# Block-wise input layout and eighteen warm-up products in a four-layer graph network kernel

**Trace summary.** One profiled execution on the slowest core, in us unless ns is written; L12 is line 12 of the kernel. 1 busy time (PEld: TensorE's weight loads), 2 busy tenths in 40 slices (PEclk: granted clock), 3 DMA queues, 4 the chain that ended last, 5 costly groups with the idle time before them and its releaser, 6 DMA issues.

```text
span 134.5 us, 2770 instructions; the slowest of 8 cores (130.5 to 134.5 us)
## 1 busy us (share of the span) xinstructions
PE 122.4 (91%) x801; PEld 106.3 (79%) x801; DVE 111.0 (83%) x405; ACT 89.1 (66%) x319; POOL 63.6 (47%) x95
## 2 busy tenths in 40 slices
PE   6939999999979879989999999999999899999960
PEld 5519899999968868969999999989887677578630
DVE  1244819999999999988999878957989999999673
ACT  3234010999979892598735644569678999878970
POOL 3012304335448384467474376983896326344220
PEclk9999999999999999999999999999999999999998
DMA  4889981000000000000000000000000000000323
GB/s 105 90 227 335 338 329 59 7 2 0 0 5 0 0 0 0 5 0 2 0 0 7 2 0 0 5 0 0 2 0 0 5 0 0 0 0 10 117 78 117
DMA packets 4257, 6.22 MB, mean 46 GB/s; under 512 B 657, under 2 KB 2705, under 8 KB 4114
## 3 DMA queue, kind: packets, MB, share of 16 engines
q1 hardware_dynamic: 3952, 6.03, 15.0%
q10 hardware_dynamic: 290, 0.01, 0.1%
HBM read 4.99 MB, written 1.05 MB: 45 GB/s over the span
## 4 chain that ended last, share of the span: by engine, by line
PE 55%; DVE 22%; ACT 7%; DMA 6%; issue 4%; POOL 3%; SPq 1%; DVEq 0%; ACTq 0%
PE ps L458 44%; DMA w_in<-in_w 6%; DVE scratch L1239 3%; PE ps L558 3%; PE ps L641 2%; ACT val L1003 2%; DVE work L1361 2%; DVE nmax L1351 2%; PE ps L582 2%; DVE work L1344 2%; ACT work L990 1%; ACT work L1019 1%; POOL rstd L331 1%; DVE work L1444 1%; PE ps L591 1%
## 5 line engine op out<-in xcount | busy, mean ns | idle before, releaser
L331 POOL TENSOR_TENSOR rstd<-mv,minus_half 128x1 f32<-128x1 f32 x32 | 19.5, 615 | 28.2 <-DVE mv L1314 27.8
L458 PE MATMUL ps<-w_s,split 128*128 128x260 f32 (+1 forms) x192 | 28.3, 299 | 0.0
L458 PEld LDWEIGHTS ps<-w_s,split 128*128 128x128 f32 x192 | 25.4, 198 | 0.3
L458 PE MATMUL ps<-val,work 128*128 128x256 f32 x64 | 17.9, 387 | 0.5 <-issue 0.3
L1307 DVE BATCH_NORM_STATS2 stats<-res 128x6 f32<-128x256 f32 x32 | 13.1, 416 | 4.8 <-DMA res<-in_x 3.1
L458 PE MATMUL ps<-w_in,hTf 128*128 128x258 f32 x64 | 16.2, 387 | 0.4 <-ACT hTf L952 0.4
L355 POOL TENSOR_SCALAR work<-work,rden 128x128 f32<-128x128 f32 x24 | 9.1, 382 | 14.7 <-DVE rden L1410 14.5
L349 POOL TENSOR_TENSOR split<-work,split 128x512 fp32r<-128x512 f32 x8 | 10.8, 1348 | 7.5 <-DVE split L1381 7.5
L966 ACT ACTIVATE work<-work,nmax 128x128 f32<-128x128 f32 x32 | 12.6, 418 | 1.9 <-DVE nmax L1351 1.9
L458 PEld LDWEIGHTS ps<-w_in,hTf 128*128 128x128 f32 x64 | 11.4, 190 | 2.4 <-issue 0.8
L337 POOL TENSOR_TENSOR work<-work,rden 128x512 f32<-128x512 f32 x8 | 8.7, 1086 | 8.3 <-DVE rden L1356 8.3
(11 more groups left out here) (111 smaller groups left out, 306.5 us busy)
## 6 DMA issues: line engine op xcount, KB each, us to landing
w_in<-in_w SPq DMA_DIRECT2D x4, 256.0 KB, 9.2
res<-in_x SPq DMA_DIRECT2D x4, 256.0 KB, 7.2
rows_s<-in_rows SPq DMA_DIRECT2D x1, 1024.0 KB, 11.0
out<-res SPq DMA_DIRECT2D x8, 128.0 KB, 1.7
adj_s<-in_adj SPq DMA_DIRECT2D x2, 256.0 KB, 8.4
w_in<-in_w SPq DMA_DIRECT2D x1, 512.0 KB, 9.2
wl_in<-in_wl SPq DMA_DIRECT2D x1, 256.0 KB, 7.5
alt_in<-in_alt SPq DMA_DIRECT2D x1, 256.0 KB, 9.2
```

The lines of the kernel that those rows point to most:

```text
L331: nc.gpsimd.tensor_tensor(rstd[:, p, g:g + 1], mv[:, p, g, 1:2], minus_half[:, :], ALU.pow)\
L458: return nc.tensor.matmul(out_, lhsT, rhs, start=start, stop=stop)
```

**Timings so far.**

| | before |
|---|---|
| median of 3 runs | 136.15 us (135.52 to 136.66) |
| profiled execution, own time | 136.28 us |
| span of its slowest core (5) | 134.5 us |
| spans of cores 0 to 7 | 134.0, 132.1, 130.5, 134.0, 132.1, 134.5, 130.6, 133.5 us |
| busy on core 5: TensorE / VectorE / ScalarE / GpSimd | 122.4 / 111.0 / 89.1 / 63.6 us |
| busy VectorE, core 0, 20 to 30 us and 30 to 60 us | 10.00 us and 29.66 us |
| loads of x and adj, each | 256 KB, 7.2 us and 8.4 us to landing |

**Reference program.**

```python
h = relu(layernorm(x)); x = x + L0(adj, h)   # GAT, 4 heads of 128, W1 (256x512), then W2 (512x256)
h = relu(layernorm(x)); x = x + L1(h, adj)   # bilinear scores, masked softmax, elu
h = relu(layernorm(x)); x = x + L2(h, adj)   # additive scores, softmax cut to the top 16, elu
h = relu(layernorm(x)); x = x + L3(h, adj)   # additive scores, softmax, elu
```

**Change tried.**

`WARM_UP` goes from 7 to 18. The host lays x out as 4 blocks (one for each pair) of 128 nodes x 2 graphs x 256, and adj as 2 blocks of 128 nodes x 4 graphs x 128, so that each load reads one contiguous block of DRAM. Before, the rows of a load (2 KB for a partition) lay 8 KB apart for x and 4 KB apart for adj. What lands in SBUF, and where, is as before.

```diff
-WARM_UP = 7
+WARM_UP = 18
...
             def load_x(p):
-                sp.dma_start(res[0][:, p, :, :], x[:, p * G:(p + 1) * G, :]).then_inc(sem(f"x_in{p}"), 16)
+                sp.dma_start(res[0][:, p, :, :], x[p]).then_inc(sem(f"x_in{p}"), 16)
 
             def load_adj(half):
                 pairs = slice(half * G, (half + 1) * G)
-                graphs = slice(half * G * G, (half + 1) * G * G)
-                sp.dma_start(adj_s[:, pairs, :, :].rearrange("p q g n -> p (q g) n"), adj[:, graphs, :]).then_inc(sem(f"adj_in{half}"), 16)
+                sp.dma_start(adj_s[:, pairs, :, :].rearrange("p q g n -> p (q g) n"), adj[half]).then_inc(sem(f"adj_in{half}"), 16)
...
-    def nodes_first(a):
-        return np.asarray(a).transpose(1, 0, 2)
-
-    split = {"x": x, "adj": adj}
+    def nodes_first(a, graphs):
+
+        m = np.asarray(a)
+        return m.reshape(-1, graphs, NODES, m.shape[2]).transpose(0, 2, 1, 3)
+
+    split = {"x": (x, G), "adj": (adj, G * G)}
...
-        for name, a in split.items():
-            per_core[core][f"in_{name}"] = np.ascontiguousarray(nodes_first(a[core * GRAPHS:(core + 1) * GRAPHS]))
+        for name, (a, graphs) in split.items():
+            per_core[core][f"in_{name}"] = np.ascontiguousarray(nodes_first(a[core * GRAPHS:(core + 1) * GRAPHS], graphs))
```

**Predicted.** Until about 20 us TensorE's order of work was taken as the bound. A 4 us gain less 1 us of delay took about 3 us off the end, with at most 0.5 us for layout: 133.2 us, range 131.2 to 136.0.

**Effect.** Faster: a run takes 3.2% less time than it did.

| | before | after |
|---|---|---|
| median of the runs | 136.36 us (135.52 to 136.66, 4 runs) | 132.07 us (131.44 to 133.96, 4 runs) |
| ratio, 95% interval | | 0.968, 0.9614 to 0.9746 |
| spans of cores 0 to 7, profiled execution | 134.0, 132.1, 130.5, 134.0, 132.1, 134.5, 130.6, 133.5 us | 129.4, 129.4, 129.2, 129.3, 129.7, 128.9, 129.9, 132.2 us |
| first `bias_values0` starts, the 8 cores | 16.42 to 19.98 us | 14.75 to 15.50 us, core 7 17.70 us |

The account below looks back on a forecast made before the run.

Parts of the forecast that it names:

- The first bias of VectorE sets the end.: VectorE's first bias, after TensorE's first values: core 2 against core 0, 3.56 us in gives 3.5 us out.
- The clock rises near 5 us, and the warm-up ends between 7 and 9 us.: TensorE's start: eleven more products cost 2.6 us at double clock, 5.3 us at the old pace; b1 ends by 8.5 to 12 us.
- 9.5 us of work from 10 us on become about 5 us, a gain of 4 us.: TensorE up to the first value: 1.09 us transposes, 5.92 us products, about 2.5 us between them, halved at 2.4 GHz.
- Less 1 us of delay on the slowest core.: Turning of W1's half 0: longer warm-up fills idle time where it lands at 10 us, otherwise delays by up to 2 us.
- The layout brings at most 0.5 us.: Landing of W1's half 0: contiguous blocks only take gaps out of DRAM, worth at most 0.5 us.
- The clock could fall again in the score columns.: Score columns, after a clock low through all eighteen products: half 0 turned 2 us later, 138 us; chance of slower 0.08.

**Why the prediction was right.**

**The main cause.** The kernel went from 136.36 to 132.07 us (ratio 0.968) chiefly because, with eighteen unbroken products in front, TensorE's clock is at 2.4 GHz before the preparation of W1 and, on nearly all cores, stays there up to the first values. The eight products just ahead of these values took 1.97 us on seven of eight cores instead of 3.76 us on all eight. Seven products had raised the clock as well, on six of eight cores at 4.5 to 5.7 us, but it fell at 8.0 to 9.1 us, well ahead of the first values; what the eleven more bought is a clock that holds. With the eighteen products alone, in the old layout, the ratio was 0.9836 (0.9764 to 0.9907); with the new layout alone, and seven products, 0.9921. The product of the two is 0.976, against 0.968 (0.9614 to 0.9746) for both; whether the rest is more than the runs' uncertainty is open.

**"The first bias of VectorE sets the end."** Right, and over a wider range than it was read from. The first bias is VectorE's first read of TensorE's values. Span less first bias, for cores of five kernels:

| kernel, core | first bias | span | difference |
|---|---|---|---|
| before, 0 | 19.98 us | 134.0 us | 114.0 us |
| before, 2 | 16.42 us | 130.5 us | 114.1 us |
| after, 0 | 15.10 us | 129.4 us | 114.3 us |
| after, 7 | 17.70 us | 132.2 us | 114.5 us |
| eighteen products, old layout, 4 | 15.37 us | 129.6 us | 114.2 us |
| new layout, twelve products, 1 | 13.02 us | 127.3 us | 114.3 us |
| new layout, seven and eleven products, 4 | 18.36 us | 132.4 us | 114.0 us |

**"The clock rises near 5 us, and the warm-up ends between 7 and 9 us."** It ended at 7.2 to 8.4 us, and b1 behind it at 8.7 to 9.9 us, inside the forecast of 8.5 to 12 us. The clock records of the kernel after put the rise at 4.6 us on core 7 and at 5.7 to 7.3 us on the others, so mostly later than 5 us. The Trainium skill, "TensorE: Matmul & The Clock Gate", Part 1 (the HAM clock gate), says that the throttled state is the default and that one kernel shows 6, 11 or 14 slow products from run to run. The trace agrees in kind: the same eighteen products took 5.95 to 7.18 us on eight cores of one execution.

**"9.5 us of work from 10 us on become about 5 us, a gain of 4 us."** Right. On core 0 the stretch from the turning of W1's second part to the first bias took 9.67 us before (10.31 to 19.98 us) and 5.66 us after (9.44 to 15.10 us), 4.0 us less; its 22 products took 3.51 us instead of 5.92 us.

**"Less 1 us of delay on the slowest core."** This term was wrong in its sign, and with it the size: 3 us forecast, 4.3 us measured. On the four cores that had turned the second part of W1 last (9.50 to 10.31 us) and had the longest spans (133.5 to 134.5 us), the turning began 0.12 to 0.87 us earlier, not 1 us later. The delay did come on the other four, 1.5 to 2.3 us against the forecast of up to 2 us, but they were not the slowest. The layout is not needed for it: with eighteen products and the old layout the turning began at 9.27 to 10.00 us on the same four cores.

**"The layout brings at most 0.5 us."** With seven products this term was too small: the layout alone gave a ratio of 0.9921 (0.9887 to 0.9955), or 1.1 us. The packets were as many and as large, 4257 of them before and after; but x of the first pair was first read at 4.97 to 5.69 us instead of 6.18 to 8.42 us. With seven products the second part of W1, queued behind that x, was turned from 6.65 to 8.02 us instead of 7.38 to 10.31 us. With only x in blocks it was 6.30 to 8.22 us. I had asked how many packets and how large, and not how far apart in DRAM. Behind eighteen products the earlier landing hardly shows on a core that keeps the clock: where the warm-up took 6.83 us in both layouts the first bias came at 15.13 us (new) and 15.14 us (old). The kernels differ in how many cores lost the clock, 3 of 32 against 18 of 32. Whether the layout does that, or only the moments at which the clock rose in these executions, is not shown. The Trainium skill, "DMA: Bandwidth & Descriptors", Latency and other measured facts, reports slower copies at large power-of-two row pitches, from 512 KiB up, and advises padding or contiguous tiles. The pitch here was 8 KB; the runs show an earlier landing with contiguous blocks, and none shows the mechanism.

**"The clock could fall again in the score columns."** Together with a clock that stays low through all eighteen products this was the way to a slower kernel, priced at 138 us. The low clock did not come: it rose among the eighteen on all 16 cores of the two profiled executions, old layout and new. The fall does happen: with the whole change on 3 of 32 cores, with eighteen products and the old layout on 18 of 32, with twelve products on 17 of 40. It never brought the time near 138 us (the longest execution of the three kernels took 134.91 us), since the part before the fall still ran fast: in the profiled executions of these kernels such cores needed 129.6 to 132.2 us.

**What to carry to other kernels.**

Read TensorE's clock at the start from the duration of one known product, core by core, and price a warm-up by what it gives to the next stretch that another engine waits for. The slowest core is the metric: with twelve products the cores that kept the clock needed 127.3 to 127.8 us, with eighteen in the same layout 128.9 to 129.9 us, and yet the kernel with twelve was worse (ratio 0.981 against 0.968), since half of its cores in the profiled execution lost the clock; the longer warm-up pays about 2 us on each core as an insurance. Keep the warm-up in one row, in front of light work, and give the first loads contiguous blocks, since here the load queued behind x landed earlier too.

**What the runs showed of the hardware.**

- A busy TensorE is not enough to raise the clock. With seven products in front and eleven behind b1, five cores were at 1.2 GHz from 1.24 to about 12.3 us with no idle time; between their two rows of warm-up products stood four transposes and the two b1 products, whose weights have one row. There the clock records show the rise at 13.1 to 13.6 us. Nor is it enough to hold it: with twelve products in one row one core had 3.00 of 3.00 us busy from 6 to 9 us, and its clock fell at 10.1 us in the score columns, products of two columns each. With eleven warm-up products directly ahead of the second turning of W1 and the score columns no core of eight lost it once it was up (one execution).
- Which cores lose the clock changes from execution to execution. In the two profiled executions with eighteen products, old layout and new, the five cores whose eighteen took 5.70 to 6.41 us, that is whose clock rose first, lost it, and the eleven with 6.44 to 7.18 us kept it. Two of the five had no idle time of TensorE up to the fall. With twelve products there was no such order: cores with 4.37 us and with 5.49 us lost it, cores with 4.43 to 5.25 us kept it. The cause was not tried.
- A granted clock of 1.00 near the start is no evidence. With seven products in front and eleven behind b1, the windows of one core read 1.00 from 9 to 12 us while its warm-up products took 0.46 us each, the speed of 1.2 GHz (0.26 us on a core at 2.4 GHz); the core's first clock record is the rise at 13.6 us. The mean of a core carries the same flaw: before the change two cores whose clock had not risen by 17 us read 0.992 and 0.995, and six that rose and fell read 0.953 to 0.966.
